# Router, ranking and scatters of two sparse expert layers moved into the attention stages before them

## The chip, the cores and the metric

One NeuronCore of a Trainium2 chip runs the whole network in one launch. The engines are TensorE (PE: matmuls; PEld: the loads of the stationary operand), VectorE (DVE), ScalarE (ACT), GpSimd (POOL) and SyncE (SP, which issues DMAs); each takes its own instructions in order, and they wait for each other on semaphores. The metric is the time of one launch on the device, in microseconds; lower is better.

## The reference, cut to what matters

Four layers over 8 sequences of 512 tokens with 128 channels; each layer is an attention-like part and a feed-forward part, each added to its input and normalised. The order is softmax attention with a sliding window of 128 (L0), dense top-k experts, a gated recurrence, a ternary feed-forward, softmax attention with a chunk mask (L2), a sparse expert layer, linear attention over positive features (L3), and a sparse expert layer with an exact GELU and a shared expert. The two sparse layers compute, from the normalised output `x` of the attention before them:

```python
logits = xf @ gate_w + gate_b                      # 8 experts
top_w, top_i = jax.lax.top_k(logits, 2)
gw = jax.nn.softmax(top_w, axis=-1)
for e in range(E):
    h = act(xf @ w1[e] + b1[e])
    out = out + combine[:, e:e+1] * (h @ w2[e] + b2[e])
```

Every token is thus handled by two of eight experts of size 128 x 512 x 128, weighted by the softmax of its two best logits.

## The kernel before, in words

All eight stages run one after the other, each over 8 chunks (one sequence, 512 tokens, each); the activations stay in SBUF three times: by tokens (`x_tok`) and by channels, split in a high and a low part (`x_hi`, `x_lo`). A matrix product is three matmuls, high x high, high x low and low x high (`product3`, lines L313 to L315).

**Softmax attention** (`softmax_attention`, for L0 with `windowed` and for L2 without). Four groups of four heads per chunk. For each head a few slots (2 in L0, 3 in L2) of scores are computed twice: once with rows as queries, of which DVE takes the maximum (`max_slot`, banks `SM`, L619 and L622, then L877), once turned round (`exp_slot`, banks `SE`, L640 and L643, then ACT's exponential L784). A slot is one or two score matmuls, each followed by matmuls of `ident16` with a 128 x 128 mask block that add the mask. The order of the work is written out by hand as a loop over groups `g` and slots `s`: the group's exponential slots, the next group's maximum slots ahead of them, and at fixed `s` the projections, transposes and the normalisation of the chunk before. Two PSUM banks, A (projections) and B (transposes), are handed on in the fixed order of `EVENTS`; a producer waits until the bank's last reader is through.

**Sparse expert layer** (`sparse_ffn`). First the router: per chunk, `logits` (12 matmuls of 8 columns), DVE's choice of the two best (`choose`), `rank` on PE (how many tokens went to an expert before this one), `place` on DVE (the slot of each token), and POOL's scatter of the chunk's rows to their slots in DRAM (`slot_x`), 8 indirect DMAs a chunk. Then `plan` makes a table of 23 tiles of 512 slots, SP loads each tile's rows (`xs`) and expert weights (`ew`), and PE turns the rows (`turn_in`, bank TX), DVE splits them (`lower_x`), and the tile is computed in four units `u` of up-projection, with the down-projection three units behind. `turn_y`/`take_y` turn a tile's result and POOL scatters it to `token_y`; at the end the two results of each token are combined. In L2 the whole router runs ahead of the tiles. In L3 (`shared`) 8 dense jobs of the shared expert come first, and the router of chunk `j + 1` runs beside job `j`.

**Linear attention** (`linear_attention`). A software pipeline over chunks. PE, ACT and DVE hand one PSUM bank, TB, to and fro: per chunk the transposed `x_new` of two chunks ago (X), the transposed attention output (AT), the output projection (WO) and its transpose (Y). `Norm` computes residual and normalisation; its `pool_root` on POOL takes the root between DVE's statistics and DVE's scaling.

## Time and profile before

| what | value |
| --- | --- |
| median of 3 runs | 2565.53 us (2565.19 to 2580.77) |
| profiled execution | 2568.03 us, its span 2566.2 us |
| PE, PEld busy | 2040.1 us (79%), 1511.2 us |
| DVE, ACT, POOL busy | 1615.4 us (63%), 1225.1 us (48%), 619.5 us (24%) |
| mean granted TensorE clock | 0.89 of full speed |

The stages stand in the trace about like this, in us from the start of the span: L0 attention 21 to 502, its experts to 690, recurrence to 801, ternary to 1090, L2 attention to 1625, L2 router 1626 to 1730, L2 tiles and combination to 1966, linear attention to 2195, L3 dense jobs with router to 2327, L3 tiles to 2504, combination to 2566. A busy share is an average over stages with different limits, so each stage is read by its own waits. PE's busy time is modelled to each matmul's end, which overlaps the next one's start; how long a matmul holds PE is read from the distance of starts.

### The profile page before, as it was taken

What the parts mean: (1) busy time and instruction counts of PE and PEld (TensorE: products, weight loads), DVE (VectorE), ACT (ScalarE), POOL (GpSimd) and SP (SyncE); (2) the same over time, 40 slices, a digit from 0 to 9 for tenths busy, and PEclk for the clock granted to TensorE, in tenths of its full rate; (3) what the DMA queues carried; (4) which work ended last, traced back from release to release, by engine and by line L of the source; (5) the groups of instructions that cost most, each with busy time, mean ns of one, the idle gap of its engine ahead of it and who ended that gap; (6) DMA issues with size and microseconds to landing.
All of it is one profiled execution on the core that took longest, in us unless ns stands there. A gap on an engine that the chain in (4) does not pass through costs nothing. (4 is left out here: it accounts for less than half of the span.)

```text
span 2566.2 us, 41022 instructions
## 1 busy us (share of the span) xinstructions
PE 2040.1 (79%) x13060; PEld 1511.2 (59%) x13060; DVE 1615.4 (63%) x4344; ACT 1225.1 (48%) x2077; POOL 619.5 (24%) x590
## 2 busy tenths in 40 slices
PE   6999999758655999889999999509953887676990
PEld 4777777545434777656666666406742766455760
DVE  4677777559866555467777777316657776345665
ACT  3555555436433455446666666107741222345770
POOL 3112121239610000010000000364551000353552
PEclk9999999879766999989999999559985999688995
DMA  5233433324100000000000000026632000115653
GB/s 195 63 104 113 138 112 127 113 93 160 54 29 17 4 8 8 15 21 22 21 20 20 20 20 18 30 84 201 209 116 79 5 12 11 48 37 178 196 172 101
DMA packets 74269, 191.91 MB, mean 75 GB/s; under 512 B 14780, under 2 KB 33119, under 8 KB 64816
## 3 DMA queue, kind: packets, MB, share of 16 engines
q1 hardware_dynamic: 55104, 125.28, 15.7%
q0 software_dynamic: 19056, 65.29, 7.3%
q8 instruction: 54, 0.88, 0.1%
q14 instruction: 55, 0.45, 0.1%
HBM read 104.99 MB, written 57.72 MB: 63 GB/s over the span
## 5 line engine op out<-in xcount | busy, mean ns | idle before, releaser
L784 ACT ACTIVATE L_attn_probs<-L_attn_SE 128x384 f32<-128x384 f32 (+1 forms) x640 | 337.6, 533 | 373.8 <-PE L_attn_SE L643 367.2
L877 DVE TENSOR_REDUCE L_attn_mx<-L_attn_SM 128x1 f32<-128x256 f32 (+3 forms) x1024 | 400.5, 435 | 159.7 <-PE L_attn_SM L622 155.6
L195 POOL TENSOR_TENSOR rstd<-ve,m_half 128x4 f32<-128x4 f32 x48 | 51.3, 1069 | 1317.5 <-DVE ve L189 1317.5
L640 PE MATMUL L_attn_SE<-L_attn_qm_st,L_attn_k_head 128*128 128x256 f32 (+2 forms) x1024 | 351.9, 387 | 7.0 <-DVE L_attn_qm_st L897 6.3
L619 PE MATMUL L_attn_SM<-L_attn_k_head,L_attn_q_st 128*128 128x256 f32 (+2 forms) x1024 | 341.3, 381 | 18.1 <-DVE L_attn_mx L877 10.6
L2663 DVE TENSOR_TENSOR L_ffn_h_lo<-L_ffn_h,L_ffn_h_hi 128x512 fp32r<-128x512 f32 x216 | 151.4, 701 | 179.9 <-ACT L_ffn_h_hi L2474 177.6
L622 PE MATMUL L_attn_SM<-L_attn_masks,ident 128*128 128x128 bf16 x1408 | 259.7, 229 | 0.0
L643 PE MATMUL L_attn_SE<-L_attn_masks,ident 128*128 128x128 bf16 x1408 | 257.2, 227 | 0.0
L2473 ACT ACTIVATE L_ffn_h<-L_ffn_H,L_ffn_ew 128x512 f32<-128x512 f32 x216 | 148.7, 689 | 209.5 <-PE L_ffn_H L315 203.3
L619 PEld LDWEIGHTS L_attn_SM<-L_attn_k_head,L_attn_q_st 128*128 128x128 f32 x1024 | 201.4, 197 | 73.0 <-DVE L_attn_mx L877 38.4
L2338 POOL DMA_INDIRECT token_y<-L_ffn_ytok,L_ffn_home x184 | 193.1, 1049 | 194.9 <-DVE L_ffn_ytok L2597 149.6
L640 PEld LDWEIGHTS L_attn_SE<-L_attn_qm_st,L_attn_k_head 128*128 128x128 f32 x1024 | 201.1, 196 | 43.1 <-ACT L_attn_probs L784 31.5
L622 PEld LDWEIGHTS L_attn_SM<-L_attn_masks,ident 128*128 128x128 bf16 x1408 | 106.7, 98 | 81.8 <-issue 36.8
L661 PE MATMUL L_attn_OT<-L_attn_probs,L_attn_vals 128*32 128x256 f32 (+3 forms) x2048 | 150.5, 400 | 1.2 <-ACT L_attn_probs L784 1.2
L2332 POOL DMA_INDIRECT slot_x<-L_ffn_xrow,L_ffn_slot x128 | 125.2, 978 | 99.0 <-DVE L_ffn_slot L2530 62.8
L2474 ACT ACTIVATE L_ffn_h_hi<-L_ffn_H,L_ffn_ew 128x512 fp32r<-128x512 f32 x216 | 147.2, 681 | 0.0
L643 PEld LDWEIGHTS L_attn_SE<-L_attn_masks,ident 128*128 128x128 bf16 x1408 | 105.4, 97 | 61.3 <-issue 14.5
L1298 DVE TENSOR_TENSOR ter_h_lo<-ter_hid,ter_h_hi 128x512 fp32r<-128x512 f32 x96 | 66.5, 692 | 98.6 <-ACT ter_h_hi L1243 98.6
L1884 POOL TENSOR_TENSOR L_ffn_acc<-L_ffn_acc,L_ffn_yw 128x512 f32<-128x512 f32 x64 | 104.2, 1657 | 38.2 <-DVE L_ffn_yw L2120 38.1
L313 PE MATMUL L_ffn_H<-L_ffn_xt_hi,L_ffn_ew 128*128 128x512 f32 x184 | 82.5, 448 | 37.3 <-DVE L_ffn_xt_lo L2575 30.1
L313 PE MATMUL ter_B<-ter_h_hi,ter_w_hi 128*128 128x512 f32 x256 | 104.4, 408 | 1.8 <-DVE ter_h_lo L1298 1.4
L315 PE MATMUL ter_B<-ter_h_hi,ter_w_lo 128*128 128x512 f32 x256 | 101.4, 396 | 0.0
(409 smaller groups left out, 4659.3 us busy)
## 6 DMA issues: line engine op xcount, KB each, us to landing
L_ffn_ew<-split_w SPq DMA_DIRECT2D x47, 1026.5 KB, 6.2
split_w<-es_both POOLq DMA_DIRECT2D x17, 1026.5 KB, 5.6
slot_x<-es_zero POOLq DMA_DIRECT2D x8, 2080.0 KB
L_attn_k_head<-L_attn_k_st SPq DMA_DIRECT2D x256, 64.0 KB, 2.0
L_ffn_wt<-L_ffn_weight_rows SPq DMA_DIRECT2D x8, 2048.0 KB, 7.2
x_tok<-x_new SPq DMA_DIRECT2D x48, 256.0 KB, 2.3
L_ffn_xs<-slot_x SPq DMA_DIRECT2D x46, 260.0 KB, 2.9
es_raw<-in_L_ffn_w POOLq DMA_DIRECT2D x17, 514.5 KB
```

The costliest lines, as they stand in the source:

```text
L313: pe.matmul(out, w_hi, x_hi, start=start, stop=False)
L619: pe.matmul(SM[s % 2][:, col:col + nb * P], q_st[g % 2][:, a * P:(a + 1) * P], k_head[g][:, r, b0 * P:(b0 + nb) * P], start=True, stop=False)
L622: mm = pe.matmul(SM[s % 2][:, mcol:mcol + P], net.ident16[:], masks[:, table, :], start=False, stop=k == len(mk) - 1)
L640: pe.matmul(SE[s % NSE][:, col:col + nb * P], k_head[g][:, r, a * P:(a + 1) * P], qm_st[g % 2][:, b0 * P:(b0 + nb) * P], start=True, stop= ...
L643: mm = pe.matmul(SE[s % NSE][:, mcol:mcol + P], net.ident16[:], masks[:, 2 + table, :], start=False, stop=k == len(mk) - 1)
L661: mm = pe.matmul(OT[QUAD * r:QUAD * r + QUAD, u0 * P:(u0 + nu) * P], vals[:, a, GH * g + r, :], probs[(g * N + b * GH + r) % NP][:, used:u ...
L784: act.activation(probs[(g * N + s) % NP][:, lo:hi], SE[s % NSE][:, lo:hi], ACT.Exp).then_inc(exp_done, 1)
L877: last = dve.tensor_reduce(mx[:, GH * g + r, a:a + 1], SM[s % 2][:, used:used + nu * P], AX.X, ALU.max)
L2338: pool.indirect_dma_start(net.token_y, bass.IndirectOffsetOnAxis(home[t % 4][:, j:j + 1], 0), ytok[t % 2][:, blk(j)], None, bounds_check=2 ...
L2473: act.activation(h[u][:], H[u][:], func, bias=bias)
L2474: act.activation(h_hi[u][:], H[u][:], func, bias=bias).then_inc(h_hi_ready, 1)
L2663: dve.tensor_tensor(h_lo[u][:], h[u][:], h_hi[u][:].bitcast(F32), ALU.subtract).then_inc(h_lo_ready, 1)
```

## The change

A new class `Gate` holds router, ranking, placing and scatter of one sparse layer, one chunk at a time, with one buffer of each kind. `softmax_attention` (for L2) and `linear_attention` call its parts for the chunk two before the current one, and for the last two chunks in their `after()`; `sparse_ffn` keeps only `plan` and the tiles. The logits are now computed as one product over 512 columns with the router's weights stationary, biased and staged by ACT (`lg_t`), and turned by four transposes, so that banks A and B (TB in linear attention) have three more events a chunk. POOL, not ACT, copies the chunk's rows, from `x_new`. The DVE work per chunk is about what it was. A gate spans attention and expert stage, in an outer `Layer`, whose exit is one more barrier.

Two things beside it. A tile's rows are turned in unit 0 of the tile before, not in unit 1, and `turn_y` moves from unit 0 to 1, `take_y` from 0 to 2. And the masks are added in another order: in L0 one matmul of 512 mask columns opens the bank and the scores are added to it; in L2 a slot's score matmuls come together and its masks behind them.

```diff
+    def pe_logits(self, pe, bank, c):
+        return product3(pe, bank[:], self.hi[:], self.lo[:], self.net.x_hi[:, at(c)], self.net.x_lo[:, at(c)])
+    def act_logits(self, act, bank):
+        return act.activation(self.lg_t[:], bank[:], ACT.Identity, bias=self.raw[:, P:P + 1])
+    def pe_turn(self, pe, bank):
+        for j in range(NB):
+            mm = pe.transpose(bank[:, j * P:(j + 1) * P], self.lg_t[:, j * P:(j + 1) * P], self.net.ident[:])
+        return mm
...
+    def dve_read(self, dve, bank):
+        return dve.tensor_copy(self.lg[:], tile3(bank[:])[:, :, 0:E])
+    def dve_best(self, dve, c):
+        for j in range(NB):
+            ins = dve.max(self.top[:, j, :], self.lg[:, j, :])
+        ins.then_inc(self.stepped, 1)
+    def dve_which(self, dve, c):
+        dve.wait_ge(self.stepped, self.STEPS * c + 1)
+        settle(dve, self.net)
+        for j in range(NB):
+            ins = dve.max_index(self.idx[:, j, :], self.top[:, j, :], self.lg[:, j, :])
+        ins.then_inc(self.stepped, 1)
+        dve.tensor_tensor(self.d2[:, bass.ds(c * NB, NB)], self.top[:, :, 1], self.top[:, :, 0], ALU.subtract)
...
+    def dve_place(self, dve, bank, c, free):
+        dve.tensor_tensor(self.pos[:], bank[:, 0:NB * E].rearrange("p (j e) -> p j e", e=E),
+                          self.base[:].unsqueeze(1).broadcast_to([P, NB, E]), ALU.add).then_inc(self.stepped, 1)
+        dve.wait_ge(self.stepped, self.STEPS * c + 5)
...
+    def pool_stage(self, pool, norm, c):
+        pool.wait_ge(norm.xn_ready, c + 1)
+        wait(pool, self.sent, 16 * 2 * NB * c)
+        wait(pool, self.staged, c)
+        settle(pool, self.net)
+        pool.tensor_tensor(self.xrow[:, :, D], self.xrow[:, :, D], self.more_tokens[:], ALU.add).then_inc(self.staged, 1)
+        pool.tensor_copy(self.xrow[:, :, 0:D], tile3(self.net.x_new[:])).then_inc(self.row_staged, 1)
+    def pool_send(self, pool, c):
+        pool.wait_ge(self.row_staged, c + 1)
+        pool.wait_ge(self.staged, c + 1)
+        pool.wait_ge(self.slot_ready, c + 1)
+        settle(pool, self.net)
+        for i in range(2 * NB):
+            pool.indirect_dma_start(self.net.slot_x, bass.IndirectOffsetOnAxis(self.slot[:, i:i + 1], 0),
+                                    self.xrow[:, i % NB, :], None).then_inc(self.sent, 16)
...
-                  body=["K2", "Q2", "K3", "Q3", "WO", "K0", "Q0", "V", "K1", "Q1"],
-                  lag=["WO"], new=["K0", "Q0", "V", "K1", "Q1"], after=["WO"]),
+                  body=["K2", "Q2", "G", "K3", "Q3", "WO", "K0", "Q0", "V", "K1", "Q1"],
+                  lag=["WO"], new=["K0", "Q0", "V", "K1", "Q1"], after=["G", "WO", "G+"]),
         "B": dict(before=["VT", "T0"],
-                  body=["O3", "T1", "AT", "O0", "T2", "Y", "O1", "T3", "X", "O2", "VT", "T0"],
-                  lag=["O3", "AT", "Y", "X"], new=["VT", "T0"], after=["O3", "AT", "Y", "X"]),
+                  body=["O3", "GT", "T1", "AT", "O0", "GR", "T2", "Y", "O1", "T3", "X", "O2", "VT", "T0"],
+                  lag=["O3", "AT", "Y", "X"], new=["VT", "T0"],
+                  after=["O3", "GT", "AT", "GR", "Y", "X", "GT+", "GR+"]),
...
+                    gate.pool_begin(pool)
+                    norm.pool_root(pool, 0)
+                    gate.pool_stage(pool, norm, 0)
+                    with pool.Fori(1, NC) as c:
+                        norm.pool_root(pool, c)
+                        gate.pool_send(pool, c - 1)
+                        gate.pool_stage(pool, norm, c)
+                    gate.pool_send(pool, NC - 1)
...
+                def max_masks(s):
+                    if windowed:
+                        pe.matmul(SM[s % 2][:], net.ident16[:], mask_rows(*MAX_MASK[s % SLOTS]), start=True, stop=False)
+                        return
...
+                def max_slot(c, g, s):
+                    max_wait(c, g, s)
+                    if windowed:
+                        max_masks(s)
...
+                            if s == AT_G and g == 0 and lag2 is not None:
+                                gate_logits("G", c - 1, c, lag2)
+                            if s == AT_GT and g == 0 and lag2 is not None:
+                                gate_turn("", c)
+                            if s == AT_GR and g == 1 and lag2 is not None:
+                                gate_rank("", c, lag2)
...
+    TB_BODY = ["X", "AT", "WO", "G", "Y", "GT", "GR"]
+    TB_AFTER = ["X", "AT", "WO", "G", "Y", "GT", "GR", "X+", "G+", "GT+", "GR+"]
...
-                        norm.pe_turn_x(pe, lag2, TB, 4 * lag2 + X_)
+                        norm.pe_turn_x(pe, lag2, TB, tb("X", c))
                     if lag is not None:
-                        attn_t(lag)
+                        attn_t(c, lag)
                     features_of_q(c)
                     if lag is not None:
-                        out_proj(lag)
+                        out_proj(c)
+                    if lag2 is not None:
+                        gate_logits("", c, lag2)
                     if more:
                         to_tokens(c + 1)
                     if lag is not None:
-                        norm.pe_turn_y(pe, lag, TB, 4 * lag + Y_)
+                        norm.pe_turn_y(pe, lag, TB, tb("Y", c))
                     keys_values(c)
+                    if lag2 is not None:
+                        gate_turn("", c)
                     if more:
                         to_features(c + 1)
                     outputs(c)
+                    if lag2 is not None:
+                        gate_rank("", c, lag2)
 
                 def after():
-                    norm.pe_turn_x(pe, NC - 2, TB, 4 * (NC - 2) + X_)
...
+                with pool.Fori(0, NC - 1) as c:
+                    gate.pool_stage(pool, norm, c)
+                    norm.pool_root(pool, c + 1)
+                    gate.pool_send(pool, c)
+                gate.pool_stage(pool, norm, NC - 1)
+                gate.pool_send(pool, NC - 1)
...
-            return t if 0 <= t < TILES and u == (3 if t == 0 else 1) else None
-        def gated(j):
-            return j if j < JD else None
+            return t if 0 <= t < TILES and u == (3 if t == 0 else 0) else None
...
                         up(j, u)
-                        if u == 0 and j >= 2:
+                        if x_after(j, u) not in (None, 0):
+                            turn_in(x_after(j, u))
+                        if u == 1 and j >= 2:
                             turn_y(j - 2)
-                        if gated(j) is not None and u == 0:
-                            rank(j)
-                        if gated(j) is not None and u == 1 and j + 1 < NC:
-                            logits(j + 1)
                         if lagged_unit(j, u) is not None:
                             down(*lagged_unit(j, u))
-                        if x_after(j, u) is not None:
-                            turn_in(x_after(j, u))
+                        if x_after(j, u) == 0:
+                            turn_in(0)
...
+def third_layer(nc, net):
+    with Layer(nc) as ctx:
+        gate = Gate(nc, ctx, net, "L2_ffn")
+        softmax_attention(nc, net, "L2_attn", False, gate)
+        sparse_ffn(nc, net, "L2_ffn", gate, 0, False, 0)
```

PE in L0 attention, the loop body: a maximum slot and an exponential slot (`SM`, `SE` are the score banks, `k_head`, `q_st`, `qm_st` keys and queries). Before:

```order
L619 MATMUL L_attn_SM<-L_attn_k_head,L_attn_q_st 128x256
L622 MATMUL L_attn_SM<-L_attn_masks,ident 128x128
L619 MATMUL L_attn_SM<-L_attn_k_head,L_attn_q_st 128x256
L622 MATMUL L_attn_SM<-L_attn_masks,ident 128x128 x2
L640 MATMUL L_attn_SE<-L_attn_qm_st,L_attn_k_head 128x256
L643 MATMUL L_attn_SE<-L_attn_masks,ident 128x128 x2
L640 MATMUL L_attn_SE<-L_attn_qm_st,L_attn_k_head 128x256
L643 MATMUL L_attn_SE<-L_attn_masks,ident 128x128 x2
```

Now:

```order
L831 MATMUL L_attn_SM<-L_attn_masks,ident 128x512
L814 MATMUL L_attn_SM<-L_attn_k_head,L_attn_q_st 128x256 x2
L842 MATMUL L_attn_SE<-L_attn_masks,ident 128x512
L823 MATMUL L_attn_SE<-L_attn_qm_st,L_attn_k_head 128x256 x2
```

Three or four mask matmuls of 128 columns a slot have become one of 512, and the two score matmuls follow each other.

PE in linear attention, the second half of the loop body (`a_hi` the attention output, `qkv_t` and `normed` the next chunk's projections, KV its products). Before:

```order
L315 MATMUL lin_TB<-lin_a_hi,L_attn_w_lo 128x512
...
L1427 MATMUL lin_A<-ident,lin_qkv_t 128x128 x4
...
L152 MATMUL lin_TB<-ident,y_stage 128x128 x4
...
L1487 MATMUL lin_KV<-lin_vals,lin_k_feat 128x144 x16
...
L1427 MATMUL lin_A<-ident,lin_normed 128x128 x4
...
L1497 MATMUL lin_KV<-lin_kv,lin_q_feat 128x144 x16
```

Now:

```order
L468 MATMUL lin_TB<-lin_a_hi,L_attn_w_lo 128x512
...
L466 MATMUL lin_TB<-x_hi,L_ffn_g_hi 128x512
...
L1744 MATMUL lin_A<-ident,lin_qkv_t 128x128 x4
...
L303 MATMUL lin_TB<-ident,y_stage 128x128 x4
...
L1816 MATMUL lin_KV<-lin_vals,lin_k_feat 128x144 x16
...
L196 MATMUL lin_TB<-ident,L_ffn_g_lg_t 128x128 x4
...
L1744 MATMUL lin_A<-ident,lin_normed 128x128 x4
...
L1826 MATMUL lin_KV<-lin_kv,lin_q_feat 128x144 x16
...
L203 MATMUL lin_TB<-L_ffn_g_both,L_ffn_g_counting 128x32
```

The router's product stands ahead of the next chunk's transposes, its turning ahead of `to_features`, and the ranking at the end of the body.

DVE in linear attention, the end of the same body (`n_lo` the next chunk's low part, `attn` the output). Now:

```order
L1997 TENSOR_TENSOR lin_n_lo<-lin_A,lin_n_hi 128x512 x2
...
L213 COPY L_ffn_g_lg<-lin_TB 128x32
L218 MAX L_ffn_g_top<-L_ffn_g_lg 128x8 x4
...
L225 MAX_INDEX L_ffn_g_idx<-L_ffn_g_top,L_ffn_g_lg 128x8 x4
...
L2022 TENSOR_SCALAR lin_den<-lin_KV 128x32
...
L243 TENSOR_TENSOR L_ffn_g_pos<-lin_TB,L_ffn_g_base 128x32
...
L256 CAST L_ffn_g_slot<-L_ffn_g_slot_f 128x8
...
L2002 TENSOR_SCALAR lin_k_feat<-lin_F 128x512 x4
```

Before, `lin_den` followed `n_lo` at once and `k_feat` of the next chunk followed `lin_attn`: choice and placing are new between them.

## Rows read from the trace of the kernel before

**Rows 1.** Stages in windows: us, busy (instructions) by engine, PEclk, DMA share, GB/s.

```profile
57.00:500.00 443.00, 432.68 (x4284) 338.24 (x4283) 304.79 (x887) 244.55 (x427) 85.33 (x89) 1.00 0.35 112
...
1090.00:1625.00 535.00, 503.41 (x3696) 324.18 (x3696) 374.07 (x954) 313.39 (x578) 15.77 (x14) 0.97 0.08 20
...
1967.00:2195.00 228.00, 177.73 (x1056) 147.34 (x1056) 153.07 (x353) 58.03 (x99) 8.21 (x9) 0.93 0.03 11
2195.00:2328.00 133.00, 85.11 (x374) 66.73 (x375) 53.55 (x256) 49.83 (x82) 63.50 (x64) 0.74 0.18 59
```

**Rows 2.** Timeline of PE in L0 attention: start us, us, engine, line, operation [idle before].

```profile
252.31 0.28 PE L619 MATMUL L_attn_SM<-L_attn_k_head,L_attn_q_st 128*128 128x256 f32 x1
252.44 0.23 PE L622 MATMUL L_attn_SM<-L_attn_masks,ident 128*128 128x128 bf16 x1
...
254.07 0.36 PE L619 MATMUL L_attn_SM<-L_attn_k_head,L_attn_q_st 128*128 128x256 f32 x1
254.27 0.28 PE L622 MATMUL L_attn_SM<-L_attn_masks,ident 128*128 128x128 bf16 x2
254.37 0.36 PE L619 MATMUL L_attn_SM<-L_attn_k_head,L_attn_q_st 128*128 128x256 f32 x1
...
254.61 0.36 PE L619 MATMUL L_attn_SM<-L_attn_k_head,L_attn_q_st 128*128 128x256 f32 x1
```

**Rows 3.** Waits of PE in L2 attention, 1120 to 1600: total us, times, longest.

```profile
PE L_attn_SM L619 <- DVE L_attn_mx L877: 6.2, 11, 0.9
PE L_attn_SE L640 <- DVE L_attn_qm_st L897: 5.5, 25, 0.8
```

**Rows 4.** Timeline of L2 router; last row, of the DMA view, scatters, us to landing.

```profile
1628.30 0.34 PE L313 MATMUL L_ffn_TX<-L_ffn_w_hi,x_hi 128*128 128x8 f32 x1 [4.63 <-DMA L_ffn_counting<-in_counting]
...
1639.34 1.10 POOL L2332 DMA_INDIRECT slot_x<-L_ffn_xrow,L_ffn_slot  x1 [17.99 <-DVE L_ffn_slot L2530]
...
1688.13 0.17 DVE L2564 CAST L_ffn_e_u<-L_ffn_e_f 128x23 uint32<-128x23 f32 x1
...
1719.25 0.96 POOL L2332 DMA_INDIRECT slot_x<-L_ffn_xrow,L_ffn_slot  x1 [0.30 <-issue]
1722.67 0.35 SPq L2294 DMA_DIRECT2D L_ffn_xs<-slot_x  x1
...
1729.70 0.77 PE L313 MATMUL L_ffn_H<-L_ffn_xt_hi,L_ffn_ew 128*128 128x512 f32 x1 [3.35 <-DMA L_ffn_ew<-split_w]
...
slot_x<-L_ffn_xrow,L_ffn_slot POOLq DMA_INDIRECT x128, 2.3
```

**Rows 5.** Timeline, end of L2 attention: POOL's last root, the last `x_lo`.

```profile
1620.34 1.01 POOL L195 TENSOR_TENSOR rstd<-ve,m_half 128x4 f32<-128x4 f32 x1 [29.86 <-DVE ve L189]
...
1624.34 0.69 DVE L229 TENSOR_TENSOR x_lo<-L_attn_bank_B,x_hi 128x512 fp32r<-128x512 f32 x1 [1.83 <-ACT x_hi L224]
```

**Rows 6.** Timeline of linear attention, two steady chunks.

```profile
2041.82 0.69 ACT L1547 ACTIVATE y_stage<-lin_TB,L_attn_raw 128x512 f32<-128x512 f32 x1 [3.77 <-PE lin_TB L315]
...
2066.65 1.47 PE L1427 MATMUL lin_A<-ident,lin_qkv_t 128*128 128x128 f32 x12
...
2066.85 0.69 ACT L1547 ACTIVATE y_stage<-lin_TB,L_attn_raw 128x512 f32<-128x512 f32 x1 [3.77 <-PE lin_TB L315]
```

**Rows 7.** Timeline of L3: first dense job, a router wait, last dense jobs, first tile.

```profile
2202.60 0.79 PE L313 MATMUL L_ffn_H<-x_hi,L_ffn_ew 128*128 128x512 f32 x1 [1.48 <-DMA L_ffn_ew<-split_w]
...
2292.15 0.38 PE L313 MATMUL L_ffn_TX<-L_ffn_w_hi,x_hi 128*128 128x8 f32 x1 [2.97 <-DVE L_ffn_slot L2530]
...
2326.67 0.76 PE L313 MATMUL L_ffn_H<-L_ffn_xt_hi,L_ffn_ew 128*128 128x512 f32 x1 [3.84 <-issue]
```

**Rows 8.** Timeline of L2 tiles: first matmul of two tiles following each other.

```profile
1803.20 0.50 PE L313 MATMUL L_ffn_H<-L_ffn_xt_hi,L_ffn_ew 128*128 128x512 f32 x1 [0.64 <-DVE L_ffn_xt_lo L2575]
...
1810.57 0.50 PE L313 MATMUL L_ffn_H<-L_ffn_xt_hi,L_ffn_ew 128*128 128x512 f32 x1 [0.64 <-DVE L_ffn_xt_lo L2575]
```

**Rows 9.** Groups by line: operation, shapes, count, busy us, mean ns, idle before.

```profile
L2663 DVE TENSOR_TENSOR L_ffn_h_lo<-L_ffn_h,L_ffn_h_hi 128x512 fp32r<-128x512 f32 x216 | 151.4, 701 | 179.9 <-ACT L_ffn_h_hi L2474 177.6
...
L2133 DVE TENSOR_TENSOR L_ffn_h_lo<-L_ffn_h,L_ffn_h_hi 128x512 fp32r<-128x512 f32 x64 | 67.1, 1048 | 7.2 <-ACT L_ffn_h_hi L2012 7.2
```

More of the change, by code:

```diff
@@ L200, in dve_scale @@
         wait(dve, self.x_saved, 16 * c)
+        if self.gate is not None:
+            wait(dve, self.gate.row_staged, c)
         if not self.last and self.shared is None:
@@ L557, in _ @@
                 sp.dma_start(masks[:], dram["masks"]).then_inc(masks_loaded, 16)
-                chunks(sp, before, body, after)
+                if gate is not None:
+                    gate.sp_begin(sp)
+                chunks(sp, before, body, after, first=FIRST)
                 norm.sp_end(sp)
@@ new lines, in exp_scores @@
+                def exp_scores(g, s):
+                    r, slot = s % GH, exp_slots[s // GH]
+                    for k, (a, b0, nb, col, u0, nu, mk) in enumerate(slot):
+                        mm = pe.matmul(SE[s % NSE][:, col:col + nb * P], k_head[g][:, r, a * P:(a + 1) * P],
+                                       qm_st[g % 2][:, b0 * P:(b0 + nb) * P], start=not windowed and k == 0,
+                                       stop=windowed and k == len(slot) - 1)
+                    if windowed:
+                        mm.then_inc(sexp_full, 1)
@@ L829, in after @@
                     outputs(NC * GROUPS - 1)
+                    if gate is not None:
+                        gate_stage("G", NC)
                     attn_upper(NC)
@@ L970, in _ @@
                 dve.wait_ge(zeroed, 3)
-                chunks(dve, before, body, after)
+                chunks(dve, before, body, after, first=FIRST)
 def gated_recurrence(nc, net):
@@ L2520, in place @@
[L2520 to L2530 removed]
+                    ins.then_inc(p_stepped, 1)
```

539 lines of the change are left out of this document (326 added, 213 removed).

## The prediction, made before the changed kernel had run

> **What bounds the kernel now.** I read the busy times by stage first, then the timeline at the places that the change touches, then the waits of PE. The stages have different limits. In L0 attention PE has hardly a gap, 432.7 of 443 us, while DVE is busy for 69% [rows 1]. In L2 attention it is PE again, but DVE now holds it a little: it waits 6.2 us for maxima and 5.5 us for `qm_st` in 480 us [rows 3]. In linear attention no engine is full (PE 178, DVE 153 of 228 us): the stage is a chain between PE, ACT and DVE that repeats every 25.0 us, from one `y_stage` to the next [rows 6]. The L2 router is bound by POOL: 64 scatters from 1639.34 to 1719.25, one every (1719.25 - 1639.34) / 63 = 1.27 us, and the first tile starts only at 1729.70 [rows 4]. In L3 the router hangs between dense jobs: PE waits up to 2.97 us for DVE's placing, the granted clock over the stretch is 0.74, and the 8 jobs take 2202.60 to 2326.67, 124 us [rows 1, 7]. The tiles are bound by PE, except for 0.64 us in each, before its first matmul, for the low part of its rows; a tile takes 1810.57 - 1803.20 = 7.37 us [rows 8].
>
> **The sum, part by part**, against the profiled execution.
>
> *L0 masks.* A 256-column score holds PE for 0.13 us where its weights' load is hidden (252.31 to 252.44) and 0.20 behind a mask; a score with two masks takes 0.30 and with one 0.24 [rows 2], so a slot, with 3.5 masks on average, 0.57. A mask of 128 columns adds about 0.05, thus one of 512 0.21. The first score behind it finds its weights loaded (0.13), the second has 256 columns to hide the load under: 0.13 to 0.20. The new slot is 0.47 to 0.54; no row shows a score behind a score, and I take 0.48, near the hidden end, because a mask of 0.05 us already leaves only 0.07 exposed. 512 slots by 0.09 is 46 us (bounds 15 and 51). Less PE time means that DVE, whose work stays, goes from 69 to about 76%; L2 attention at 70% pays 11.7 us for that [rows 1, 3], so I give back 10 (0 to 15). **-36** (0 to -51). The Trainium skill, "TensorE: Matmul & The Clock Gate", section on LDWEIGHTS, has the load depend on columns alone, 107 ns for 128 by its formula, which would hide it wholly: 51 before waits instead of 46. The rows fit it but don't show that pair.
>
> *L2 attention, the six gates inside the loop.* Scores set together save half an exposed load, 0.04 us by 256 slots: -10 (-20 to 0). Each gate adds on PE three matmuls of 512 columns (3 by 0.21 and an exposed load, 0.7), four transposes (12 take 1.47 [rows 6], so 0.5) and eight small ones (0.3 in the old router), 1.5 us: +9. DVE gets about 3.3 us a chunk into some 20 us of idle, (535 - 374) / 8 [rows 1]; it reads maxima later at four places, +1 us a chunk: +6 (0 to +20). ACT's extra 0.7 and POOL's scatters, 10.1 us a chunk of 63, have cover. Together **+5** (-10 to +30).
>
> *Its end and the L2 router.* Before, POOL's last root is done at 1621.35, the stage at 1625.03 [rows 5], and the first tile starts at 1729.70. Now the gates of the last two chunks stand at the end. The first delays the root by some 1.5 us, to 1622.8. Then POOL alone sets the end: 8 scatters (10.1), the wait for their landing (2.3 us [rows 4]), the copy of the last chunk's rows (1.6), 8 more scatters (10.1): 1647. A barrier as between the stages now (0.9), `plan` (it began at 1683.6 and its table was ready at 1688.3, 4.7 us; half hidden before, bare now), the load of rows and weights to the first matmul, 1729.70 - 1722.67 = 7.0 [rows 4], and 0.9 for SP to read the table: 1660.4. **-69** (-62 to -73).
>
> *Linear attention, loop.* Here the new work lies on the chain. The product for the logits waits until ACT has read TB (0.69 [rows 6]) and takes 0.8; only then come the next chunk's transposes, and ACT stages the logits before its squares: +1.9 us. DVE's choice (in the old router 2.0 us from the read of the logits to `both`) and its placing (1.0), 3.3 us with the gaps, stand in its queue before `attn` and before the next `k_feat`; so does the ranking. The turn of the logits waits until DVE has read Y, and `to_features` stands behind it, which costs 0.3. In all +5.3 a chunk in five bodies and 3.5 in the last: **+30** (+18 to +60). The lower end is if the new waits hide in the old ones (about 6 us of DVE's 25 are idle).
>
> *Linear attention, end.* As above, but with every step on TB one after the other: root +2.4 us, first placing 5 us behind it, 8 scatters, landing, copy, 8 scatters: the stage ends 28 us later than the last `x_lo` did. **+28** (+22 to +34).
>
> *L3 dense jobs.* Without the router a job is the work of a tile less the wait of 0.64 and the 0.5 of turning rows: 7.37 - 1.14 = 6.2 us [rows 8], and ACT's nine operations by 0.69 are 6.2 too; I take 6.3. 8 by 6.3, 2.5 for the low clock at the start and 3 for tile 0's rows, which are turned just ahead of it, make 56 instead of 124; the weights are asked for 0.9 us earlier, and tile 0 runs at full clock (2.4): **-71** (-62 to -74).
>
> *Tiles.* The rows are turned 1.8 us sooner, so the 0.64 us goes; what comes next is PE's own 6.73 and ACT's 6.2, now 92% busy. 44 intervals by 0.58: **-25** (-15 to -28). `turn_y` loses nothing: its bank is read a unit and more before it is filled again.
>
> *Barriers*, two more: **+2**.
>
> Sum: -36 + 5 - 69 + 30 + 28 - 71 - 25 + 2 = **-136**. The profiled execution took 2568 us, 2.5 more than the median; from the median the prediction is 2565.5 - 136 = **2430 us**.
>
> **The rivals.**
>
> *The clock falls in linear attention.* PE would stand for about 3 us between the end of KV and the turn of the logits, with other gaps in the same chunk. Behind the gap of 2.97 us at 2292.15 matmuls run at the lower level, 1.2 GHz, and the L3 stretch was granted 0.74; linear attention was granted 0.93 with its start and end [rows 1, 7]. If some 4 us of each chunk's KV and feature products run at half speed, on the path, it is +25: 2455. For: the gap is as long. Against: the rest of the chunk is denser. The same page of the Trainium skill says in its part on oscillation that idle gaps of that order bring the low clock back in every round, which would make this case the likelier one; the rows show one such gap, not a rhythm of them.
>
> *The masks give nothing*, since the second score's load stays exposed and DVE's lateness eats the rest: 2466.
>
> *The scatters hold DVE.* In the L0 experts, where POOL is busy with vector work, `h_lo` takes 1048 ns against 701 in the tiles [rows 9]. If each of the 128 scatters held DVE for the difference, 0.35 us, it would be +45: 2475. Against: those 701 ns are taken beside scatters of the same kind. The Trainium skill, "SBUF — State Buffer", on who interferes with whom, has two-input DVE operations contend with GpSimd's reads of SBUF; that touches the 16 copies of rows, some 10 us at most.
>
> *Slower: the gate becomes a chain that the stage waits for.* The order by hand fixes where each engine does its part; if each link arrives after its place, PE, ACT and DVE wait in turn and a chunk costs the full chain. Alone it took 1628.30 to 1639.34, 11 us [rows 4]; with an ACT step and behind six queue items of 1.3 us it is 19. For 14 chunks that is 266 us against the 136 + 30 + 15 = 181 that are saved when the growth of the two loops is left out: +85, 2650. It decides from 13 us a chunk. Against: in L2 the links are one to five slots of 1.3 us apart.
>
> *It does less than it says*: if the scatters had not been the L2 bound. They are evenly spaced by 1.27 us with no wait for DVE, so no.
>
> **How the numbers follow.** The forecast's own case 0.52, within 2408 and 2452. The clock case 0.20, the masks 0.12, scatters 0.05; all better than forecast (no waits in L0, chain hidden in linear attention, about 2400) 0.07; slower 0.02; so much given back that nothing is left, 0.02. The range 2396 to 2478 leaves out the two last and the tails. One per cent is 26 us, about what a measurement can tell here: faster 0.95, same 0.03, slower 0.02.
>
> **What the profile would show.** L0: `y_stage` of one chunk to the next 52.5 us apart instead of 57.0, a slot at 0.48. L2 attention: 63 to 65 us a chunk. The first L2 tile 38 us after POOL's last root, with 16 scatters between them. Linear attention: 30.3 us a chunk and a granted clock near 1; 35 and less than 0.9 speaks for the clock. Dense jobs 6.3 us apart, tiles 6.8 with no wait for `xt_lo`. Wrong would be above all the linear loop, whose growth I work out, and DVE's lateness in L0.

## The result, and the profile after

The changed kernel takes 2433.99 us (median of 4 runs, 2430.11 to 2443.34), the kernel before, in the same comparison, 2566.53. The ratio is 0.9474, with an interval of 95% from 0.9442 to 0.9506. Forecast were 2430 and 2396 to 2478. The profiled execution is the slowest of the four; its span is 2441.5 us against 2566.2, that is 124.7 less. Each stage is compared here by marks that both traces have: the starts of POOL's roots, of ACT's `y_stage` and `y_sb`, and of the first `H` of the experts; the tiles are counted from the first `H` to the last `y_sb`.

| from, to | before | after | difference | forecast |
|---|---|---|---|---|
| start, last root of L0 attention | 510.2 | 492.4 | -17.8 | -36 |
| L0 experts, recurrence, ternary, to the last root | 572.6 | 572.7 | 0.1 | 0 |
| L2 attention, to its last root | 537.5 | 534.9 | -2.6 | +5 |
| this root, first L2 tile | 109.4 | 44.1 | -65.3 | -69 |
| L2 tiles | 170.4 | 150.2 | -20.2 | -13 |
| combining, start of linear attention, to its first `y_stage` | 116.8 | 119.1 | +2.3 | +1 |
| linear attention, first to last `y_stage` | 169.2 | 209.1 | +39.9 | +30 |
| last `y_stage`, first dense product | 16.5 | 50.1 | +33.6 | +28 |
| dense jobs | 124.1 | 50.5 | -73.6 | -71 |
| L3 tiles | 174.2 | 152.6 | -21.6 | -13 |
| the end | 65.3 | 65.8 | +0.5 | +1 |

The sum is right to 11 us of span and to 4 us of the medians, and three of its terms are not: L0 gave half, linear attention took more, and the tiles gave more. The stages in windows, columns as in [rows 1]:

```profile
57.00:481.00 424.00, 396.69 (x3126) 293.29 (x3126) 315.13 (x910) 247.16 (x437) 86.27 (x88) 0.99 0.36 116
...
1861.00:2130.00 269.00, 197.35 (x1149) 165.57 (x1149) 169.56 (x494) 62.78 (x106) 60.09 (x73) 0.89 0.06 21
2130.00:2223.00 93.00, 52.84 (x238) 41.86 (x238) 39.18 (x114) 46.02 (x75) 16.67 (x19) 0.74 0.20 69
```

In L0 attention PE was busy for all but 10 us of 443 [rows 1]; now it lacks 27 of 424.

**L0: the slot is as forecast, the rest is not.** PE's timeline, answering to [rows 2]:

```profile
252.63 0.39 PE L831 MATMUL L_attn_SM<-L_attn_masks,ident 128*128 128x512 bf16 x1
252.66 0.58 PE L814 MATMUL L_attn_SM<-L_attn_k_head,L_attn_q_st 128*128 128x256 f32 x2
253.09 0.39 PE L842 MATMUL L_attn_SE<-L_attn_masks,ident 128*128 128x512 bf16 x1
```

A slot is 253.09 - 252.63 = 0.46 us: beside the 0.21 estimated for the mask each of the two scores has 0.13, the value of [rows 2] for a hidden load. But PE's wait for DVE's maxima, from 190 to 480 us, was 1.3 us in 3 places and is now:

```profile
PE L_attn_SM L831 <- DVE L_attn_mx L1149: 15.1, 17, 2.0
```

And the stage starts late. DVE's `q_bias` of the kernel before, of the changed one, POOL's fills beside it, and PE's first score, in the changed one:

```profile
20.20 1.53 DVE L968 TENSOR_SCALAR L_attn_q_bias<-L_attn_raw 128x4 f32<-128x4 f32 x1
```

```profile
19.88 6.76 DVE L1273 TENSOR_SCALAR L_attn_q_bias<-L_attn_raw 128x4 f32<-128x4 f32 x1
...
19.56 7.05 POOL L734 MEMSET L_attn_k_head<- 128x2048 f32 x4
...
40.86 0.58 PE L831 MATMUL L_attn_SM<-L_attn_masks,ident 128*128 128x512 bf16 x1 [7.95 <-DMA L_attn_k_head<-L_attn_k_st]
```

An operation on four columns ends with POOL's fourth fill (26.6 us); in the kernel before it had ended with the first (21.7). ACT waits for it, the first `k_head` goes out at 28.98 instead of 24.23, and by then the weights of all later layers, which POOL asks for from 26.56 on, are in the queues (93% busy, 348 GB/s from 30 to 40 us): the first score comes at 40.9 instead of 28.3.

**The end of L2 attention.** POOL's scatters around the last chunk, then DVE's `plan` and the first tile:

```profile
1601.29 1.11 POOL L273 DMA_INDIRECT slot_x<-L_ffn_g_xrow,L_ffn_g_slot  x1 [0.20 <-issue]
...
1612.75 0.20 POOL L264 TENSOR_TENSOR L_ffn_g_xrow<-L_ffn_g_xrow,L_ffn_g_more_tokens 128x4 f32<-128x4 f32 x1 [1.51 <-DMA slot_x<-L_ffn_g_xrow,L_ffn_g_slot]
...
1614.33 1.01 POOL L273 DMA_INDIRECT slot_x<-L_ffn_g_xrow,L_ffn_g_slot  x1 [0.84 <-POOL L_ffn_g_xrow L265]
...
1623.28 0.97 POOL L273 DMA_INDIRECT slot_x<-L_ffn_g_xrow,L_ffn_g_slot  x1 [0.30 <-issue]
1630.48 0.17 DVE L2796 TENSOR_TENSOR L_ffn_n<-L_ffn_g_base,L_ffn_g_table 128x8 f32<-128x8 f32 x1 [17.51 <-PEq L74]
...
1644.09 0.76 PE L466 MATMUL L_ffn_H<-L_ffn_xt_hi,L_ffn_ew 128*128 128x512 f32 x1 [3.91 <-DMA L_ffn_ew<-split_w]
```

The two groups of eight, the wait for landing and the copy stand as forecast. The barrier doesn't: from the last scatter's end to `plan` it is 1630.48 - 1624.25 = 6.2 us, where I took 0.9. From the root's end to the first tile it is 43.0 us, where 37.6 was forecast.

**Linear attention**, one chunk on ACT, DVE and PE, answering to [rows 6]:

```profile
1970.32 0.69 ACT L1893 ACTIVATE y_stage<-lin_TB,L_attn_raw 128x512 f32<-128x512 f32 x1 [3.77 <-PE lin_TB L468]
1972.15 0.69 ACT L192 ACTIVATE L_ffn_g_lg_t<-lin_TB,L_ffn_raw 128x512 f32<-128x512 f32 x1 [1.14 <-PE lin_TB L468]
```

```profile
1973.35 1.28 DVE L1972 TENSOR_REDUCE lin_ss<-lin_sq 128x64 f32<-128x512 f32 x2 [3.03 <-ACT lin_sq L1905]
...
1984.92 0.18 DVE L213 COPY L_ffn_g_lg<-lin_TB 128x32 f32<-128x32 f32 x1
...
1989.28 0.19 DVE L2022 TENSOR_SCALAR lin_den<-lin_KV 128x32 f32<-128x32 f32 x1 [0.92 <-PE lin_KV L1826]
...
1991.79 1.29 DVE L2002 TENSOR_SCALAR lin_k_feat<-lin_F 128x512 f32<-128x512 f32 x2 [0.28 <-issue]
```

```profile
1980.83 1.11 PE L196 MATMUL lin_TB<-ident,L_ffn_g_lg_t 128*128 128x128 f32 x4 [3.05 <-DVE res L328]
```

From `y_stage` to the sums of squares it is 3.03 us; before it was 1.20. PE stands for 3.05 us ahead of the turn of the logits, since Y has not been read, and the turn of the normed rows stands behind. Chunks are 31.9 and 33.2 us apart in turn, with a granted clock of 0.95 and 0.90; before 25.0 and 1.00. What the clock costs can be read, because kernels below with the same code in this loop have chunks at 1.00: 31.1 us apart in a_masks, a_turn and a_tail. Two chunks of the changed kernel in windows, then the one of a_turn:

```profile
1970.00:2003.00 33.00, 25.22 (x148) 21.85 (x147) 21.82 (x69) 7.66 (x13) 9.55 (x11) 0.90 0.07 24
2003.00:2035.00 32.00, 24.22 (x149) 20.67 (x148) 21.95 (x69) 7.66 (x13) 9.54 (x11) 0.95 0.07 25
```

```profile
1996.51:2027.57 31.06, 22.77 (x147) 19.02 (x147) 21.74 (x68) 7.54 (x13) 8.94 (x10) 1.00 0.08 26
```

So the lower clock costs 0.9 us in one chunk and 2.1 in the next, 6 us in the four steady ones. It lies behind the gap of 3.05 us: the eight transposes of the normed rows take 1.91 us in both chunks against 1.04 in a_turn's, and the 32 matmuls of KV that follow 5.80 and 4.67 against 4.09.

**Tiles**, the matmul ahead of the turn of Y in two tiles following each other, answering to [rows 8]: 6.46 us, and PE has no wait left in them.

```profile
1723.02 0.39 PE L466 MATMUL L_ffn_H<-L_ffn_xt_hi,L_ffn_ew 128*128 128x512 f32 x1
...
1729.46 0.39 PE L466 MATMUL L_ffn_H<-L_ffn_xt_hi,L_ffn_ew 128*128 128x512 f32 x1
```

### The profile page after: what moved, and what is told of

Its sections match the earlier page's. It is cut to its first block and busy times, and to the rows that moved or that the text cites. A ratio compares the mean times of both kernels' runs of the same rounds, so it can differ in the third digit from the quotient of the medians.

```text
span 2441.5 us, 38445 instructions
## 1 busy us (share of the span) xinstructions
PE 1935.7 (79%) x11700; PEld 1424.5 (58%) x11700; DVE 1623.3 (66%) x4344; ACT 1215.7 (50%) x2077; POOL 639.4 (26%) x626
## 5 line engine op out<-in xcount | busy, mean ns | idle before, releaser
L823 PE MATMUL L_attn_SE<-L_attn_qm_st,L_attn_k_head 128*128 128x256 f32 (+2 forms) x1024 | 322.8, 382 | 4.1 <-DVE L_attn_qm_st L1169 1.9
L814 PE MATMUL L_attn_SM<-L_attn_k_head,L_attn_q_st 128*128 128x256 f32 (+2 forms) x1024 | 313.2, 380 | 9.8 <-DVE L_attn_mx L1149 9.0
L814 PEld LDWEIGHTS L_attn_SM<-L_attn_k_head,L_attn_q_st 128*128 128x128 f32 x1024 | 192.6, 196 | 56.5 <-DVE L_attn_mx L1149 29.6
L823 PEld LDWEIGHTS L_attn_SE<-L_attn_qm_st,L_attn_k_head 128*128 128x128 f32 x1024 | 189.7, 195 | 36.2 <-ACT L_attn_probs L1043 20.8
L273 POOL DMA_INDIRECT slot_x<-L_ffn_g_xrow,L_ffn_g_slot x128 | 126.1, 985 | 89.1 <-DVE L_ffn_g_slot L256 51.9
L831 PE MATMUL L_attn_SM<-L_attn_masks,ident 128*128 128x512 bf16 x256 | 100.7, 393 | 36.4 <-DVE L_attn_mx L1149 20.8
L467 PE MATMUL ter_B<-ter_h_lo,ter_w_hi 128*128 128x512 f32 x256 | 101.3, 396 | 0.0
L842 PE MATMUL L_attn_SE<-L_attn_masks,ident 128*128 128x512 bf16 x256 | 100.3, 392 | 0.9 <-DVE L_attn_qm_st L1169 0.9
L836 PE MATMUL L_attn_SM<-L_attn_masks,ident 128*128 128x128 bf16 x512 | 96.2, 229 | 0.0
L847 PE MATMUL L_attn_SE<-L_attn_masks,ident 128*128 128x128 bf16 x512 | 95.4, 227 | 0.0
```

The source lines that it names most:

```text
L467: pe.matmul(out, w_hi, x_lo, start=False, stop=False)
L814: mm = pe.matmul(SM[s % 2][:, col:col + nb * P], q_st[g % 2][:, a * P:(a + 1) * P], k_head[g][:, r, b0 * P:(b0 + nb) * P], start=not windo ...
L823: mm = pe.matmul(SE[s % NSE][:, col:col + nb * P], k_head[g][:, r, a * P:(a + 1) * P], qm_st[g % 2][:, b0 * P:(b0 + nb) * P], start=not wi ...
```

## The experiments

Three comparisons were made, each on one chip with the kernel before beside it. All kernels but the first have `q_bias` on ACT, so a_bias is what the others are set against. Spans are those of the profiled executions; what one comparison can tell in the whole time is about 0.3% either way, so smaller steps are read from the stages. The chips differ (2570 to 2580 us for the kernel before), and a_bias stands only in the first comparison: where a kernel of the other two is set against it, the whole time goes by the ratios. A stage with unchanged code differs from one execution to the next too. In the seven kernels that share L0's new code with `q_bias` on ACT and POOL's subtraction in one piece, its last root comes at 479.6 to 494.4 us (the middle one is a_bias, 485.2). Half of this lies ahead of the first `y_stage` (120.5 to 122.1, but 128.6 in a_turn). Counted from the first `y_stage` to the last root, L0 is steadier:

| L0's code | executions | first `y_stage` to last root, us |
|---|---|---|
| old order | before, a_masks | 381.6, 379.9 |
| old order, pieces | a_mp | 383.7 |
| new order | after, a_same and the seven | 359.2 to 365.8 |
| new order, pieces | a_pieces, a_best3 | 352.4, 351.7 |

| kernel | median us | before, same chip | ratio (95%) | span |
|---|---|---|---|---|
| a_same | 2451.8 | 2580.3 | 0.9481 (0.9435 to 0.9528) | 2456.3 |
| a_bias | 2443.8 | 2580.3 | 0.9471 (0.9442 to 0.9501) | 2442.3 |
| a_masks | 2465.3 | 2580.3 | 0.9550 (0.9523 to 0.9577) | 2464.9 |
| a_turn | 2485.2 | 2580.3 | 0.9625 (0.9599 to 0.9652) | 2487.0 |
| a_l3old | 2454.9 | 2570.1 | 0.9539 (0.9501 to 0.9577) | 2454.7 |
| a_lin | 2424.0 | 2570.1 | 0.9419 (0.9381 to 0.9456) | 2425.4 |
| a_pieces | 2430.1 | 2570.1 | 0.9446 (0.9409 to 0.9484) | 2427.0 |
| a_tail | 2434.9 | 2570.1 | 0.9460 (0.9422 to 0.9499) | 2432.7 |
| a_lin3 | 2421.2 | 2579.0 | 0.9395 (0.9369 to 0.9420) | 2420.0 |
| a_lin_dve | 2439.6 | 2579.0 | 0.9467 (0.9442 to 0.9493) | 2435.1 |
| a_mp | 2463.4 | 2579.0 | 0.9555 (0.9530 to 0.9580) | 2462.1 |
| a_best3 | 2403.9 | 2579.0 | 0.9328 (0.9304 to 0.9352) | 2401.7 |

**The start of L0: a_same and a_bias.** The first has no edit. The second:

```diff
-dve.tensor_scalar(q_bias[:], w.raw[:, BIAS:BIAS + 4], w.raw[:, BIAS + 10:BIAS + 11], None, ALU.mult).then_inc(bias_ready, 1)
+act.activation(q_bias[:], w.raw[:, BIAS:BIAS + 4], ACT.Copy, scale=w.raw[:, BIAS + 10:BIAS + 11]).then_inc(bias_ready, 1)
```

> The changed kernel once more, nothing altered. In its first profiled execution the first scores of L0 stood at 40.9 us where the kernel before had them at 28.3, and DVE's `q_bias` (128x4) took 6.76 us beside POOL's fills of `k_head` where it had taken 1.53. Theory (the two engines' order at the start is settled anew in each execution): the first scores come again at about 28 or 41 us, and the time of the execution goes with it, 2430 or 2443. Rival (the new first stage starts late by its code): 6.8 us and 41 us again. The rest of the stages within 1 us of the first profile.

> The changed kernel with `q_bias` made by ACT instead of DVE, in both softmax attentions. Theory: the late start of L0 is DVE's operation standing behind POOL's fills of `k_head`, after which the `k_head` transfers run beside the weights of the later layers; without it the first scores come at 28 us or sooner and the time is 12 to 16 us less than that of an execution that starts late, about 2420 to 2428. Rival (the start is late because of the wider masks or the new order of scores): no change, 2434, first scores at 41.

In a_same `q_bias` took 6.76 us again and the first score came at 41.8: both executions of the changed kernel that were profiled start late, so it is not settled anew each time as I thought. (Its span is 15 us above the first profile's, 10 of it in L0, where the `k_head` transfers keep PE waiting longer before the first `y_stage`.) With `q_bias` on ACT it takes 0.28 us and the first score comes at 27.2, 14.6 sooner, and the span is 14.0 less. The cause of the late start is shown: all eleven kernels with `q_bias` on ACT have their first score between 27 and 29 us. What it costs is read at the first `y_stage`, at 132.0 and 140.6 with the late start and at 121.2 in a_bias: 11 and 19 us. The span shows less, since other stages differ too: the first profile's, 2441.5, is no longer than a_bias's 2442.3. In the medians it is 8 us, within what they can tell: the unprofiled executions of a_same lie between 2437 and 2459, those of a_bias between 2441 and 2449. How often the late start comes in them can't be seen.

**The order of scores: a_masks.**

```diff
-pe.matmul(SM, ident16, mask_rows(...), start=True, stop=False)   # 512 columns, then both scores
+for a, b0, nb, col, u0, nu, mk in max_slots[s % SLOTS]:          # a score, then its masks of 128
+    pe.matmul(SM[:, col:col + nb * P], q_st[...], k_head[...], start=True, stop=False)
+    for k, (table, mcol) in enumerate(mk): pe.matmul(SM[:, mcol:mcol + P], ident16, masks[:, table, :], ...)
```

> As a_bias, but L0's scores in the order of the kernel before (a score, then its masks of 128 columns, instead of one mask of 512 columns and then two scores). Theory (the new order saves 0.10 us a slot and DVE's lateness takes back about 20 us of 51): 28 to 32 us more than a_bias, `y_stage` 57 us apart instead of 53.4. Rival (the new order gives only what the two profiles differ by at the end of L0, 18 us): 18 us more.

+22.6 us in the span, +21.5 in the median; `y_stage` 56.7 apart instead of 54.2. Neither number of mine. The new order is worth 22, or 25 at the last root of L0 (510.2 against 485.2), not 36; 16 of these 25 come behind the first `y_stage`.

**What holds DVE: a_pieces and a_mp.** In a_bias, POOL's subtraction and a DVE operation with two operands in SBUF, in the timeline of L0:

```profile
266.71 2.37 POOL L433 TENSOR_TENSOR es_both<-es_raw,es_both 128x1024 fp32r<-128x1024 f32 x1
```

```profile
267.82 1.81 DVE L1140 SCALAR_TENSOR_TENSOR L_attn_q_st<-L_attn_raw_hi,const,L_attn_raw 128x512 fp32r<-128x512 f32 x1 [0.39 <-ACT L_attn_raw_hi L1034]
```

`q_st`, 0.75 us elsewhere, ends at 269.63, 0.55 us behind POOL's end at 269.08. From 190 to 480 us such excess over the median of the same operation adds up to 14.9 us in a_bias and 3.4 in the kernel before.

```diff
-pool.tensor_tensor(both[:, EW:EB], raw[:, 0:EW], both[:, 0:EW], ALU.subtract).then_inc(lo_ready, 1)
+for k in range(4):
+    a, b = k * EW // 4, (k + 1) * EW // 4
+    ins = pool.tensor_tensor(both[:, EW + a:EW + b], raw[:, a:b], both[:, a:b], ALU.subtract)
+ins.then_inc(lo_ready, 1)
```

> As a_bias, but POOL's subtraction of 1024 columns in L0's splitting of expert weights is made as four of 256 columns. Theory (in L0 DVE's operations with two operands in SBUF stand behind that one operation of POOL, 2.4 us long, up to 1.7 us each, and since PE has no slack any more it waits for the maxima): the longest `q_st` falls from 2.4 to 1.4 us, PE's wait for `mx` in 290 us from 15 to 8, L0 7 to 10 us shorter. Rival (four operations of POOL one behind the other hold DVE as one does): no change.

> a_masks and a_pieces together: L0's scores in the old order, POOL's subtraction in four pieces. It is to be set against a_pieces, as a_masks against a_bias (21.5 us). Theory (the old order had slack for POOL's hold on DVE, so the pieces give it 1 to 3 us, and give the new order 12; thus without the hold the new order is worth its forecast): 32 to 36 us more than a_pieces. Rival (the new order is worth 21 us with or without the hold, the limit is DVE's own work): 21 us more.

In a_pieces the excess is 6.7 us, the longest `q_st` 1.29, and PE's wait for the maxima

```profile
PE L_attn_SM L834 <- DVE L_attn_mx L1154: 4.9, 14, 0.8
```

The last root of L0 comes at 472.8, 12.4 us sooner than in a_bias; 11.6 of it lies behind the first `y_stage`, and a_best3, which has the pieces too, repeats it (the table above). With the old order (a_mp against a_masks) the pieces give nothing (512.3 and 510.2): there PE hardly waits for maxima, 0.4 us without them. So without the hold the new order is worth 2462.1 - 2427.0 = 35.1 us of span, the forecast's size, and the hold takes the 12.5 between. By the ratios, across chips, it is 28 us against 20 (0.9555 - 0.9446 and 0.9550 - 0.9471), with intervals too wide to tell the two apart; the hold rests on the stages.

**The tiles: a_turn.** The diff is that of the change, undone: rows turned after `down` of unit 1, Y after `up` of unit 0.

> As a_bias, but a tile's rows are turned in the units of the kernel before, and y's turn and its reading too. Theory (each tile waits 0.64 us for `xt_lo` and PE's other transposes expose loads of weights): tiles 7.37 us apart instead of 6.46, 44 intervals by 0.91, +40 us over a_bias. Rival (the forecast's size, 0.58 a tile; the rest comes from the router no longer there, as through fewer buffers or other queues): +25 us, tiles 7.03 apart.

Tiles 7.36 us apart against 6.46: the theory, 0.9 a tile. L2's and L3's tiles take 19.9 and 20.9 us more, as forecast. The medians are 41.4 apart. The spans are 44.7 apart, but 9.2 of that is L0, whose code is the same in both, most of it ahead of the first `y_stage`; so the span proves nothing here by itself. The run undoes two moves at once, the rows' turn and that of Y; which of them costs is read from the starts. The starts of PE's matmuls in [rows 8]'s tile show where the other 0.27 was. A matmul of 512 columns is 0.23 behind the one before; the one ahead of the wait has 1.04 behind it, 0.80 more, though the profile writes 0.64 of idle time, and the first behind the wait keeps the next for 0.34, 0.10 more, with its weights' load bare. Both stand at the wait for the rows, and apart from them the changed kernel's tile has no shorter step.

**The move in L3 alone: a_l3old.** In place of the new linear stage and L3 layer, the functions of the kernel before stand unchanged.

> As a_bias, but linear attention and the sparse layer behind it as in the kernel before: the router between the dense jobs, tiles with the old units (L3 alone), nothing of it in linear attention. Read from the stages: from the first `y_stage` of linear attention to the last tile the kernel before takes 484.0 us, a_bias 464.4, and the 22 tiles' earlier turn is 20 of that. Theory (the move of L3's router gains nothing: +40 in the loop and +31 behind it against 71 in the dense jobs): +20 us over a_bias, all of it the tiles. Rival (the forecast's sum, -13 for the move): +33 us.

+12.4 us of span, so neither. By the marks of the table, against a_bias: linear attention to its last root -45.0, its end -31.5, dense jobs +70.9, tiles and end +20.6, start -2.1. Without the tiles' 20.6 the old arrangement would be 8 us faster. Between the two first profiles the same three stages come out even (+39.9, +33.6, -73.6), and the dense jobs of the old code took 124.1 us in one execution and 120.7 in the other. So the move of L3's router costs 0 to 8 us where 13 were forecast as its gain. All of the gain of moving routers is L2's.

**The order in linear attention: a_lin, a_lin_dve, a_lin3.**

```diff
 PE:   out_proj(c)
-      gate_logits; to_tokens(c + 1); turn_y; keys_values(c); gate_turn; to_features(c + 1)
+      to_tokens(c + 1); gate_logits; keys_values(c); turn_y; to_features(c + 1); gate_turn
 ACT:  y(c)
-      gate_stage; squares; root
+      squares; gate_stage; root
```

> As a_bias, but inside linear attention PE makes the logits after the next chunk's transposes, turns Y behind the product of KV, and turns the logits behind the transposes of the normed rows; ACT stages the logits behind the two squares. Nothing else moves. Theory (of the 7.5 us by which a chunk grew, 1.8 is the squares waiting for the staged logits and 2.3 the turn that waits for Y with everything of PE behind it; 3.9 is DVE's choosing and placing, which stays): 28.5 us a chunk instead of 32.5, granted clock 1.00, 24 us less in six chunks. Rival (the growth is DVE's work and PE's clock, the order of these steps is of no account): 32 us a chunk, at most 5 us less.

> As a_lin, with the four searches of an index in linear attention's gate made five times (sixteen more, by 0.14 us, 2.2 us a chunk), into tiles that nobody reads. Theory (DVE's work for the gate is on the chain of a chunk at its full length): 31.2 us a chunk, 17 us more over the eight chunks than a_lin. Rival (DVE is idle for 8 of 29 us and takes it up in its gaps): 29 us a chunk, 0 to 5 us more.

> As a_lin, but in linear attention DVE places a chunk's tokens (1.5 us) behind the next chunk's features of K instead of ahead of them. Theory (what is left of the loop's growth, 4.0 us of 29.0, is DVE's choosing and placing, ahead of the features that PE waits for): 27.5 us a chunk, 8 to 10 us less than a_lin. Rival (behind the features it lies ahead of x's scaling and turn, where it costs as much): 29 us a chunk.

a_lin: 29.0 us a chunk, two of them in windows:

```profile
1997.70:2026.70 29.00, 22.89 (x149) 19.03 (x148) 21.64 (x69) 7.55 (x13) 9.55 (x11) 1.00 0.08 27
2026.70:2055.70 29.00, 22.88 (x150) 19.07 (x149) 21.65 (x69) 7.53 (x13) 9.56 (x11) 1.00 0.08 27
```

The granted clock is back at 1.00 in three chunks, and the growth of a chunk falls from 7.5 to 4.0 us. Of these 3.5 us the order itself gives 2.1 (31.1 to 29.0 at the same clock), the clock the rest. The stage's six spacings take 172.0 us instead of 188.7, the span is 16.9 less; of my 24 the last chunks, which this edit hardly touches, gave little. a_lin_dve: 187.8 for the six, 15.8 more than a_lin, and 18 us from the first `y_stage` to the last root. Two of its chunks, at either side of a fall of the clock:

```profile
1961.60:1992.80 31.20, 22.89 (x149) 19.05 (x148) 23.84 (x100) 7.56 (x14) 8.93 (x10) 1.00 0.08 25
1992.80:2026.00 33.20, 25.23 (x149) 20.78 (x148) 23.82 (x100) 7.50 (x14) 10.17 (x13) 0.90 0.07 24
```

At the same clock it is 31.2 against 29.0: the 2.2 us of added work are on the chain at their full length, as forecast. 2.0 more comes where the clock falls to 0.90. The added work is choosing; placing is only tried in a_lin3. That gave nothing, 29.3 a chunk, the rival. PE now waits at another place, in four chunks:

```profile
PE lin_TB L303 <- DVE x_new L358: 4.6, 4, 1.2
```

Behind the features of K the placing lies ahead of x's scaling, which is on the same chain.

**The last chunk's own rows: a_tail.** POOL between the scatters, and DVE in linear attention's end:

```diff
+for i in range(8): scatter(slot, xrow, i)          # chunk NC - 2
+    if i == 3: stage xlast from x_new              # chunk NC - 1, a buffer of its own
-norm.dve_scale(NC - 1); gate_read(NC - 2)
+gate_read(NC - 2); norm.dve_scale(NC - 1)
```

> As a_bias, but the last chunk has its own buffer of rows and its own slots, which POOL fills between the scatters of the chunk before it, and at the end of linear attention DVE reads the logits of the last chunk but one ahead of scaling the last. Theory (between the last two groups of scatters lie 1.5 us for the landing and 1.6 for the copy, and in linear attention the first of these groups waits for DVE's order): the first L2 tile 1.5 us sooner after POOL's last root, the first dense product 5 us sooner, in all 6 to 7 us less, less than this measurement can tell in the whole time but to be seen in the stages. Rival (slots of the last chunk come no sooner): 0.

In linear attention the first dense product comes 38.3 us behind the last root instead of 43.3 (41.4 to 43.3 in the kernels with the same end, 42.4 and 38.9 in a_lin3 and a_best3), though the root itself 1.2 later: 3 to 5 us, less this 1.2. In L2 it is 43.7 instead of 44.4, less than the 0.9 by which the other kernels differ there (43.5 to 44.4): nothing. The span is 9.6 less, but 4.7 of it is the loop, where the clock's falls differ from one execution to the next (184.0 to 188.7 in the kernels that share its order).

**All together: a_best3.** The diffs above: a_bias, a_pieces, a_lin, a_lin3, a_tail.

> All that helped, in one: q_bias on ACT, POOL's subtraction in pieces, the linear stage in a_lin's order with the placing behind the next features, and the last chunk's own rows. If the parts add, against a_bias: -12 for the pieces, -17 for the order, -9 for the placing, -5 for the rows: ratio to the kernel before 0.930 instead of 0.947. If the parts take from each other (the clock, POOL later with its scatters): 0.935 or more.

Ratio 0.9328 (0.9304 to 0.9352), span 40.6 less than a_bias: 15.1 at the last root of L0, 19.0 in the loop and to its last root, 4.4 behind it. Against the parts as measured alone (12.4, 16.9, and some 4 for the rows) that is no loss: the parts add, the placing's nothing included. The ratio lies between the two that I had named, and its interval doesn't decide between them. It is faster than both kernels.

## Why the prediction was right, step by step

- **L0 masks, -36: size off.** The slot was forecast at 0.48 and is 0.46. By the formula of the Trainium skill ("TensorE: Matmul & The Clock Gate", section on LDWEIGHTS) a load of 128 columns takes 107 ns. Set against a score's 0.13 us that is an estimate of a load hidden wholly, and the trace agrees. The term that failed is the give-back by DVE, put at 10 us from how much L2 waits at the same share of DVE. L0 has what L2 has not, POOL's vector work beside: 12.5 us of hold (a_pieces, a_mp). And the sum did not contain the late start: L0's -17.8 are -25.0 in a_bias and -37.4 with the pieces. An estimate from the slot alone, 512 by 0.57 - 0.46, is 56 us; so DVE takes back some 19 even with the pieces, and that this lands on -36 is in part luck. The rival "scatters hold DVE" had the kind of mechanism and the wrong work: from 1120 to 1580 us, beside 48 of the scatters, DVE's excess over the medians adds up to 0.8 us, in L0 from 190 to 480 to 14.3, and there it is POOL's splitting. The Trainium skill, "SBUF — State Buffer", on who interferes with whom, says that POOL and DVE lock a shared port for whole instructions, DVE with two SBUF inputs only against a POOL operation that reads SBUF. `q_st` against the subtraction fits that.
- **L2 attention, +5: right in kind.** -2.6; chunks at 63.2 where 63.35 were before and 63 to 65 forecast. Scores set together and gates were not tried apart, so which of the two terms was off stays open. PE's wait for maxima went from 6.2 [rows 3] to 7.4 us, that for `qm_st` from 5.5 to 1.9.
- **L2 end and router, -69: right.** -65.3. The term that failed is the barrier, 0.9 forecast and 6.2 measured behind scatters. The forecast counts a root delayed by 1.5, of which 0.9 came; that stands in the row above.
- **Linear loop, +30: right at full clock, the clock on top.** At a granted clock of 1.00 a chunk is 31.1 us, that is 6.1 more than before against 5.3 forecast: the squares' wait was forecast at 1.9 and is 1.83, DVE's choosing and placing were put at 3.3 and are 3.9 (a_lin leaves 4.0), and 0.3 is left for the turn of the logits ahead of the normed rows', as forecast. Of the 9.9 us above +30, 6 are the clock, which the sum had at nothing, 3 the 0.75 in each of the four steady chunks, and 1 the last two.
- **The clock's rival (0.20)** named the right gap, 3.05 us long, and the right place behind it, where matmuls run at 1.2 GHz; the low clock came back in each of the four steady chunks. Its price was too high: 0.9 and 2.1 us in turn, 6 us in the four steady chunks against 25. I put 4 us a chunk at half speed, and all of it on the path. It came true beside the forecast's own case and not in its place.
- **Linear end, +28:** +33.6, of which 5.3 is the same barrier (first `split_w` 6.2 us behind the last scatter).
- **Dense jobs, -71:** -73.6; jobs 6.0 us apart instead of 6.3.
- **Tiles, -25: size off.** -41.8 with tile 0, since a wait that the profile writes as 0.64 costs 0.91 from start to start (a_turn), where the sum had 0.58. Right by the row, wrong by what the row leaves out.
- **Barriers, +2:** +2.3 and +0.5.
- **The masks' rival (nothing)** is refuted by a_masks and a_mp; the gate as a serial chain would have needed 13 us a chunk, and L2 shows none, linear 7.5. Lost against the sum were 18 us in L0, 10 in the loop, 6 at its end and 4 at L2's; won were 17 in the tiles, 8 in L2 attention and 3 in the dense jobs. That 38 us lost and 28 won leave 11 is luck: the total was better than its terms.

## What to carry to other kernels

Before costing a faster engine, look for what lengthens the operations of the one that becomes late: a DVE operation twice as long as its median beside a POOL operation is a wait that no view lists. Move work into a loop that is a chain only behind what the chain waits for: the same gate cost 6.1 us a chunk ahead of the next transposes and 4.0 behind them, at the same clock, and its gap in PE's work another 1.5 by the clock. Before explaining a step of a few microseconds, look how far the same stage moves between executions of the same code: L0's end by 15 us here, its steady part by 7. Price a wait by the distance of starts with and without it, not by the idle time beside it.
